# The last group of a convolution and router kernel, sent through its tail channel by channel

## The chip, the core and the metric

One core of a Trainium2 chip runs the whole program. The metric is device time in microseconds (us) of one execution. Each kernel is run several times, and its median is compared.

## The reference

For 128 batches, 64 channels and 1024 positions:

```python
# causal convolution of each channel with its own filter K (from 64 complex modes), plus a skip term, cut by length
y = irfft(rfft(x, 2*L) * rfft(K, 2*L))[..., :L] + x * D[:, None]
z = y * (arange(L) < length[:, None])[:, None, :]
# z as 128*64 tokens of 1024 features
logits = z @ router_weight.T + router_bias            # 64 experts
scores = softmax(logits)
w = scores kept at the 8 largest, 0 elsewhere
out = x + z * w.sum(-1) + w @ expert_bias
```

## The kernel before

The 64 channels are handled as 32 groups of two (`G = 32`, `j` = 0 or 1 within the group). Positions lie on the 128 partitions in 8 chunks (`NC`), and a tile `zs` holds 8 chunks x 2 channels x 128 batches. `half` is chunks 0 to 3 or 4 to 7 (`HALF = 4`). A group goes through these steps, and each engine runs its own list in a fixed order, tied to the others by semaphores alone:

- **TensorE, `convolve(g, it, k, j, half)`** (L797 to L825): Toeplitz blocks of the filter times `u_hi` and `u_lo` (the input split into two reduced-precision parts) into the PSUM tiles `y0`, `y1`: 12 matmuls for `half` 0 and 24 for `half` 1.
- **VectorE, `masked`** (L635): `y` times the length mask into `zs`; four per group, counted by `z_half`.
- **TensorE, `logits`** (L827, matmuls on L836), **ScalarE** adds the bias and copies (L439), **TensorE, `tokens`** (L841) transposes so that tokens lie on partitions, **VectorE, `add_logits` and `top`** (L649 to L663): sum of the two halves, the 8 largest values, the negated maximum `neg_max`, the matches; **ScalarE** exponentials (L447); **VectorE, `weigh`** (L666 to L678) makes `weight2`.
- **TensorE, `weights`** (L849) transposes back, **ScalarE** copies to `weight_t` (L433), **VectorE, `low_weights`** (L683) makes its low part, **TensorE, `weight_sums`** (L859, matmul on L866) and **`bias`** (L869, matmuls on L882 and L884) give the weight sum `bank_s` and the mixed expert bias `bias_p`.
- **VectorE, `scale` and `mix`** (L690, L699) apply both to `zs`, a half at a time; **GpSimd, `residual`** (L334) adds `x`; the SP queue stores the group.

Groups are staggered. While TensorE convolves group g, it computes the logits of group g-1 and the weight sum and bias of group g-2, between the four calls of `convolve`. After the last convolution of group 31 nothing is left to convolve, and the rest runs bare, in this order on TensorE (L920 to L928): the logits of 31, sum and bias of 30, tokens of 31, the rest of the bias of 30, weights of 31, sum and bias of 31. The last of all is VectorE's `last_residual` (L702), and then the two stores of L291, one a half.

What sets the order is nothing but the text of each engine's list:

```python
            run(pe, group, G)

            logits(G - 1, UNROLL - 1)
            weight_sums(G - 2)
            bias(G - 2, 0)
            tokens(G - 1)
            bias(G - 2, 1)
            weights(G - 1)
            weight_sums(G - 1)
            bias(G - 1, 0)
            bias(G - 1, 1)
```

Of the kernel before, what the change touches and what calls it, by code (L numbers as in the profile page):

```python
# [33 lines left out]
P = 128  # L34
# [28 lines left out]
def build(nc, x, x_rev, lens, modes, d_skip, router, router_bias, expert_bias, steps, offsets, l_index,  # L63
          identity, out):
    ctx = ExitStack()
    with ctx:
# [41 lines left out]
        weight_t = sb("weight_t", [P, 2 * B], F32R)  # L108

# [35 lines left out]
        filter_p = bank_s[0:NA, 256:384]  # L145

# [53 lines left out]
        last_final = sem("last_final")  # L200
# [12 lines left out]

        def bias_in(g, half):

            if isinstance(g, int) and g >= G - 2 and half == 1:
                return y[g % 2][:, :, :].rearrange("p (t q j) b -> p t q (j b)", t=2, q=2)
            return bias_p[:, :, :, :]
# [7 lines left out]
        def _(sp):  # L226
# [72 lines left out]
        def _(pool):  # L299
# [66 lines left out]
            def group(g, it, k):  # L366
# [4 lines left out]
                if there(g - 2) and there(g - 1):  # L371
                    residual(g - 2, it, k - 2, 1)

            run(pool, group, G + 2)


        @block.scalar
        def _(act):
# [74 lines left out]
            run(act, group, G + 2)  # L453
# [3 lines left out]
        def _(dve):  # L457
# [235 lines left out]
            def mix(g, k, half):  # L693
# [5 lines left out]
                nc.vector.tensor_tensor(zv, zv, bias_in(g, half).rearrange("p t q n -> p q t n"), ALU.add)\  # L699
                  .then_inc(mixed, 1)  # L700

            def last_residual():  # L702

                cs = slice(HALF, NC)
                dve.wait_ge(x_loaded[(G - 1) % 2], 16 * (G // 2))
                dve.wait_ge(mixed, 2 * G)
                nc.vector.tensor_tensor(zs[(G - 1) % 4][:, cs, :, :], zs[(G - 1) % 4][:, cs, :, :],
                                        xs[(G - 1) % 2][:, cs, :, :], ALU.add).then_inc(last_final, 1)
# [49 lines left out]
            run(dve, group, G)  # L758

            low_weights(G - 2)  # L760
            scale(G - 2, UNROLL - 2, 0)
            mix(G - 2, UNROLL - 2, 0)
            add_logits(G - 1)
            top(G - 1)
            scale(G - 2, UNROLL - 2, 1)
            weigh(G - 1)
            mix(G - 2, UNROLL - 2, 1)
            low_weights(G - 1)
            for half in range(2):
                scale(G - 1, UNROLL - 1, half)  # L770
# [207 lines left out]
```

## Time and profile before

| What | us |
|---|---|
| Median of 3 runs (632.29 to 633.89) | 633.73 |
| The profiled execution, whole | 632.95 |
| Its span, first to last instruction | 631.1 |
| TensorE busy (share of the span) | 594.4 (94%) |
| VectorE busy | 527.6 (84%) |
| GpSimd busy | 208.3 (33%) |
| ScalarE busy | 154.8 (25%) |

The span is what the trace shows; the execution's own time is 1.85 us longer. Busy shares are means over the whole program. In the page's 40 slices (15.8 us each) TensorE is at nine tenths or more from the third slice to the 38th, and at 8 and 2 tenths in the last two, so the last 23 us differ from the rest.

### The profile page before, as it was taken

Reading aid. Unit: us, or ns where it says so; the run is one execution under the profiler, and the core shown is the slowest. Engines: PE = TensorE matmul, PEld = TensorE weight load, DVE = VectorE, ACT = ScalarE, POOL = GpSimd, SP = SyncE. Lnnn points to the kernel's source line nnn. Section 1 sums busy time; section 2 is a strip of 40 time slices with the busy share of each in tenths; the row PEclk is TensorE's granted clock in tenths of the full one; section 3 lists DMA queues with packets and bytes.
Section 4 is the critical chain, followed back from the end, with each engine's and each line's share of the span. In section 5 each row is a group of like instructions: output and inputs, shape, how many; then the busy total and the mean of one; then the engine's idle time right before and its main releaser. Section 6 shows DMA issues by size and latency. Waiting matters only on the chain.

```text
span 631.1 us, 10683 instructions
## 1 busy us (share of the span) xinstructions
PE 594.4 (94%) x3758; PEld 496.6 (79%) x3758; DVE 527.6 (84%) x892; ACT 154.8 (25%) x302; POOL 208.3 (33%) x116
## 2 busy tenths in 40 slices
PE   0599999999999999999999999999999999999982
PEld 0488888888888888888888888888888888888862
DVE  7886987899798988889878997889879897877676
ACT  4122322142202422223121422114212240221110
POOL 3350325313633135233352226331261333312223
PEclk9989999999999999999999999999999999999996
DMA  6467756778876777788777778877777787685733
GB/s 213 153 233 280 271 206 233 282 294 327 331 285 268 268 264 286 298 332 306 269 270 262 279 296 320 331 266 267 264 269 293 309 332 287 229 311 208 304 133 133
DMA packets 35940, 169.80 MB, mean 269 GB/s; under 512 B 5842, under 2 KB 6866, under 8 KB 23762
## 3 DMA queue, kind: packets, MB, share of 16 engines
q1 hardware_dynamic: 35922, 169.56, 71.4%
q8 instruction: 11, 0.18, 0.1%
q14 instruction: 7, 0.06, 0.0%
HBM read 135.40 MB, written 34.14 MB: 269 GB/s over the span
## 4 chain that ended last, share of the span: by engine, by line
PE 92%; DVE 5%; issue 1%; POOL 1%; DMA 0%; ACT 0%; DVEq 0%
PE y L823 68%; PE bank_t L836 10%; PE bias_p L882 5%; PE bias_p L884 5%; PE bank_s L790 2%; PE bank_s L866 2%; PE bank_t L855 1%; PE bank_t L845 1%; DVE cx L473 1%; DVE cx L467 1%; DVE cx L470 0%; DVE zs L690 0%; DVE zs L699 0%; POOL ph L318 0%; DMA md<-in_modes 0%
## 5 line engine op out<-in xcount | busy, mean ns | idle before, releaser
L823 PE MATMUL y<-u_hi,toe 128*128 128x512 f32 (+3 forms) x1536 | 413.3, 346 | 1.0 <-DMA toe<-filters 1.0
L823 PEld LDWEIGHTS y<-u_hi,toe 128*128 128x128 f32 x1536 | 270.9, 189 | 24.6 <-DMA toe<-filters 2.0
L334 POOL TENSOR_TENSOR zs<-zs,xs 128x1024 f32<-128x1024 f32 x63 | 151.8, 2409 | 394.0 <-DVE zs L699 394.0
L823 PE MATMUL y<-u_lo,toe 128*128 128x512 f32 (+3 forms) x768 | 265.8, 355 | 0.0
L823 PEld LDWEIGHTS y<-u_lo,toe 128*128 128x128 f32 x768 | 145.3, 189 | 16.2
L641 DVE TENSOR_TENSOR zs<-y,mask 128x512 f32<-128x512 f32 x128 | 87.8, 687 | 77.3 <-PE y L823 76.7
L690 DVE TENSOR_TENSOR zs<-zs,bank_s 128x1024 f32<-128x1024 f32 x64 | 77.4, 1209 | 4.6 <-PE bank_s L866 4.6
L676 DVE TENSOR_TENSOR weight<-kept,rsum 128x256 f32<-128x256 f32 x32 | 76.2, 2381 | 1.1
L699 DVE TENSOR_TENSOR zs<-zs,bias_p 128x1024 f32<-128x1024 f32 x62 | 75.4, 1216 | 1.6 <-PE bias_p L884 0.6
L631 DVE TENSOR_TENSOR u_lo<-us,u_hi 128x2048 fp32r<-128x2048 f32 x32 | 75.6, 2363 | 0.0
L447 ACT ACTIVATE escore<-token,neg_max 128x64 f32<-128x64 f32 x64 | 21.8, 341 | 206.9 <-DVE neg_max L659 206.9
L882 PE MATMUL bias_p<-weight_t,ebt_hi 128*128 128x256 f32 x248 | 64.0, 292 | 0.0
L836 PE MATMUL bank_t<-zs,rwt 128*64 128x256 f32 x512 | 62.3, 385 | 1.1 <-DVE weight_t L683 1.1
L384 ACT ACTIVATE u_hi<-us 128x2048 fp32r<-128x2048 f32 x32 | 60.9, 1904 | 4.7 <-PE y L823 4.7
L884 PE MATMUL bias_p<-weight_t,ebt_lo 128*128 128x256 f32 x248 | 61.4, 281 | 0.0
L836 PEld LDWEIGHTS bank_t<-zs,rwt 128*64 128x64 f32 x512 | 34.1, 136 | 26.0 <-issue 11.0
L433 ACT ACTIVATE weight_t<-bank_t 128x256 fp32r<-128x256 f32 x32 | 12.3, 385 | 149.5 <-PE bank_t L855 149.5
L884 PEld LDWEIGHTS bias_p<-weight_t,ebt_lo 128*128 128x128 f32 x248 | 47.3, 191 | 0.0
L882 PEld LDWEIGHTS bias_p<-weight_t,ebt_hi 128*128 128x128 f32 x248 | 47.3, 191 | 0.0
L790 PE MATMUL bank_s<-tab_v,tab_w 128*16 128x64 f32 x128 | 14.5, 223 | 21.7 <-DVE tab_w L516 21.7
L790 PEld LDWEIGHTS bank_s<-tab_v,tab_w 128*16 128x16 f32 x128 | 7.4, 94 | 32.7 <-issue 30.7
L439 ACT ACTIVATE logit_t<-bank_t,rbias 128x256 f32<-128x256 f32 x32 | 15.2, 476 | 52.5 <-PE bank_t L836 52.5
(89 smaller groups left out, 389.7 us busy)
## 6 DMA issues: line engine op xcount, KB each, us to landing
toe<-filters SPq DMA_DIRECT2D x63, 1024.0 KB, 7.4
us<-in_x_rev SPq DMA_DIRECT2D x32, 1024.0 KB, 13.7
xs<-in_x SPq DMA_DIRECT2D x32, 1024.0 KB, 12.1
out_dram<-zs SPq DMA_DIRECT2D x31, 1024.0 KB, 10.2
out_dram<-zs SPq DMA_DIRECT2D x2, 512.0 KB, 2.7
ebt<-in_expert_bias SPq DMA_DIRECT2D x1, 512.0 KB, 5.3
filters<-k_parts SPq DMA_DIRECT2D x32, 16.0 KB, 1.5
toe<-filters SPq DMA_DIRECT2D x1, 512.0 KB, 5.4
```

What stands on the lines that cost most here:

```text
L334: nc.gpsimd.tensor_tensor(zs[k % 4][:, cs, :, :], zs[k % 4][:, cs, :, :], xs[k % 2][:, cs, :, :], ALU.add).then_inc(final, 1)
L384: nc.scalar.activation(u_hi[k % 2][:, :, :, :], us[k % 2][:, :, :, :], ACT.Copy)\
L631: nc.vector.tensor_tensor(u_lo[k % 2][:, :, :, :], us[k % 2][:, :, :, :], u_hi[k % 2][:, :, :, :].bitcast(F32), ALU.subtract)\
L641: nc.vector.tensor_tensor(zs[k][:, cs, j, :], y[j][:, cs, :], mask[:, cs, :], ALU.mult)\
L676: nc.vector.tensor_tensor(weight2[:, :, :, :], kept[:, :, :].unsqueeze(2).broadcast_to([P, 2, 2, E]), rsum[:, :].unsqueeze(2).unsqueeze(3) ...
L690: nc.vector.tensor_tensor(zv, zv, wsum_p.unsqueeze(1).broadcast_to([P, HALF, 2 * B]), ALU.mult)\
L699: nc.vector.tensor_tensor(zv, zv, bias_in(g, half).rearrange("p t q n -> p q t n"), ALU.add)\
L790: nc.tensor.matmul(filter_p[:, j * NI:(j + 1) * NI], tab_w[:, hb, :], tab_v[:, hb, :], start=True, stop=False)
L823: ins = nc.tensor.matmul(y[j][:, lo:hi, :], toe[slot][:, part, d * P:(d + 1) * P], u[:, lo - d:hi - d, j, :], start=(n == 0), stop=(n == l ...
L836: ins = nc.tensor.matmul(logit_p[odd * E:(odd + 1) * E, :], rwt[:, 2 * q + odd, :], zs[k % 4][:, 2 * q + odd, :, :], start=(q == 0), stop= ...
L882: nc.tensor.matmul(bias_in(g, half)[:, odd, q, :], ebt_hi[:, cols], weight_t[:, :], start=True, stop=False)
L884: ins = nc.tensor.matmul(bias_in(g, half)[:, odd, q, :], ebt_lo[:, cols], weight_t[:, :], start=False, stop=True)
```

## The change

It concerns group 31 and the last steps of groups 29 and 30. Everything up to the end of group 30's convolutions keeps its order on all engines.

1. **TensorE, groups ahead.** `convolve` takes `begin` and `end`, so that a call can be cut in pieces. Sum and bias of 29 and the logits and tokens of 30 go between pieces of group 31's first channel; the weights of 30 after matmul 18 of its second call; sum and bias of 30 go ahead of and into the last call of `convolve`.
2. **By channel.** Group 31 has functions of its own (`last_logits(j)`, `last_tokens(j)`, `last_weights(j)`, `last_weight_sum(j)`, `last_bias(j, half)` on TensorE, and their partners on ScalarE and VectorE), each for one channel with 128 columns instead of 256. Channel 0's logits are computed ahead of the last call of `convolve`, its tokens after three matmuls of it. Channel 0 borrows the PSUM tile `y0` for logits, weights and bias; `bias_in` and its detour are gone.
3. **The residual of 31.** For channel 1, `place_x` writes `x` into `y1` by a matmul with the identity and the bias is added on top. For channel 0, GpSimd adds it. VectorE's `last_residual` is gone.
4. **GpSimd waits.** Residual 29 half 1 waits for the weights of 30, residual 30 for those of channel 0 of 31, and residual 31 for those of channel 1.
5. **VectorE** ends with scale and mix of channel 1 by half, chunks 4 to 7 first, and the stores follow in that order.

```diff
+        last_logit_p = (y[0][:, 0, :], bank_t[:, 0:128])
+        last_weight_p = (y[0][:, 1, :], bank_t[:, 256:384])
+        last_wsum_p = (bank_s[:, 0:128], bank_t[:, 384:512])
...
             run(sp, group, G + 2)
-            for half in range(2):
-                if half:
-                    sp.wait_ge(last_final, 1)
-                else:
-                    sp.wait_ge(final, 2 * G - 1)
+            for half in (1, 0):
                 cs = slice(half * HALF, (half + 1) * HALF)
+                sp.wait_ge(final, 2 * G - half)
+                sp.wait_ge(mixed, 2 * G + 1 - half)
...
-            run(pool, group, G + 2)
+            run(pool, group, G - 1)
+
+            residual(G - 3, G // UNROLL - 1, 1, 0)
+            pool.wait_ge(weights_ready, G - 1)
+            residual(G - 3, G // UNROLL - 1, 1, 1)
+            pool.wait_ge(weights_ready, G)
+            residual(G - 2, G // UNROLL - 1, 2, 0)
+            residual(G - 2, G // UNROLL - 1, 2, 1)
+
+            pool.wait_ge(weights_ready, G + 1)
+            pool.wait_ge(x_loaded[(G - 1) % 2], 16 * (G // 2))
+            pool.wait_ge(mixed, 2 * G - 1)
+            for half in (1, 0):
+                cs = slice(half * HALF, (half + 1) * HALF)
+                nc.gpsimd.tensor_tensor(zs[(G - 1) % 4][:, cs, 0, :], zs[(G - 1) % 4][:, cs, 0, :],
+                                        xs[(G - 1) % 2][:, cs, 0, :], ALU.add).then_inc(final, 1)
...
-            run(dve, group, G)
-
+            run(dve, group, G - 1)
+
+            last = (G - 1, G // UNROLL - 1, UNROLL - 1)
+            low_weights(G - 3)
+            scale(G - 3, UNROLL - 3, 0)
+            mix(G - 3, UNROLL - 3, 0)
+            masked(*last, 0, 0)
+            scale(G - 3, UNROLL - 3, 1)
+            add_logits(G - 2)
+            top(G - 2)
+            mix(G - 3, UNROLL - 3, 1)
+            weigh(G - 2)
             low_weights(G - 2)
+            masked(*last, 0, 1)
+            masked(*last, 1, 0)
             scale(G - 2, UNROLL - 2, 0)
             mix(G - 2, UNROLL - 2, 0)
-            add_logits(G - 1)
-            top(G - 1)
+            last_add_logits(0)
+            last_top(0)
             scale(G - 2, UNROLL - 2, 1)
-            weigh(G - 1)
+            last_weigh(0)
             mix(G - 2, UNROLL - 2, 1)
-            low_weights(G - 1)
-            for half in range(2):
-                scale(G - 1, UNROLL - 1, half)
-                mix(G - 1, UNROLL - 1, half)
-            last_residual()
+            masked(*last, 1, 1)
+            last_low_weights(0)
+            last_scale(0, 0, NC)
+            last_add_logits(1)
+            last_top(1)
+            last_mix(0, 0, NC, 1)
+            last_weigh(1)
+            last_low_weights(1)
+
+            last_scale(1, HALF, NC)
+            last_mix(1, HALF, NC, 2)
+            last_scale(1, 0, HALF)
+            last_mix(1, 0, HALF, 3)
...
-                for n, (d, p) in enumerate(work):
+                for n, (d, p) in list(enumerate(work))[begin:end]:
...
-            run(pe, group, G)
-
-            logits(G - 1, UNROLL - 1)
+            run(pe, group, G - 1)
...
+            def place_x():
+
+                pe.wait_ge(x_loaded[(G - 1) % 2], 16 * (G // 2))
+                pe.wait_ge(z_half, 4 * G)
+                for half in range(2):
+                    cs = slice(half * HALF, (half + 1) * HALF)
+                    ins = nc.tensor.matmul(y[1][:, cs, :], ident[:, :], xs[(G - 1) % 2][:, cs, 1, :], start=True,
+                                           stop=False)
+                ins.then_inc(x_placed, 1)
...
+            last = (G - 1, G // UNROLL - 1, UNROLL - 1)
+            convolve(*last, 0, 0, end=6)
+            weight_sums(G - 3)
+            bias(G - 3, 0)
+            convolve(*last, 0, 0, begin=6)
+            logits(G - 2, UNROLL - 2)
+            bias(G - 3, 1)
+            tokens(G - 2)
+            convolve(*last, 0, 1, end=18)
+            weights(G - 2)
+            convolve(*last, 0, 1, begin=18)
+            convolve(*last, 1, 0)
             weight_sums(G - 2)
             bias(G - 2, 0)
-            tokens(G - 1)
+            last_logits(0)
+            convolve(*last, 1, 1, end=3)
+            last_tokens(0)
             bias(G - 2, 1)
-            weights(G - 1)
-            weight_sums(G - 1)
-            bias(G - 1, 0)
-            bias(G - 1, 1)
+            convolve(*last, 1, 1, begin=3)
+            last_weights(0)
+            last_logits(1)
+            last_weight_sum(0)
+            last_tokens(1)
+            last_bias(0, 0)
+            last_bias(0, 1)
+            place_x()
+            last_weights(1)
+            last_weight_sum(1)
+            last_bias(1, 1)
+            last_bias(1, 0)
```

TensorE where the last call of `convolve` (channel 1, `half` 1, into `y1`) ends and the tail begins, before:

```order
L823 MATMUL y1<-u_lo1,toe3 128x512
L823 MATMUL y1<-u_hi1,toe3 128x512
L855 MATMUL bank_t<-ident,weight2 128x128 x2
L836 MATMUL bank_t<-zs3,rwt 64x256 x8
L866 MATMUL bank_s<-weight_t,ones 128x256
L882 MATMUL bias_p<-weight_t,ebt_hi 128x256
L884 MATMUL bias_p<-weight_t,ebt_lo 128x256
```

TensorE, with the change, where that call begins:

```order
L989 MATMUL bias_p<-weight_t,ebt_lo 128x256
L1033 MATMUL y0<-zs3,rwt 64x128 x8
L930 MATMUL y1<-u_hi1,toe3 128x512 x2
L930 MATMUL y1<-u_lo1,toe3 128x512
L1041 MATMUL y0<-ident,logit_t 128x128
L987 MATMUL bias_p<-weight_t,ebt_hi 128x256
L989 MATMUL bias_p<-weight_t,ebt_lo 128x256
```

and where it ends:

```order
L930 MATMUL y1<-u_hi1,toe3 128x512
L1048 MATMUL y0<-ident,weight2 128x128
L1033 MATMUL bank_t<-zs3,rwt 64x128 x8
L1056 MATMUL bank_s<-weight_last,ones 128x128
L1041 MATMUL bank_t<-ident,logit_t 128x128
L1075 MATMUL y0<-weight_last,ebt_hi 128x128
L1077 MATMUL y0<-weight_last,ebt_lo 128x128
```

The logits of channel 0 (`y0<-zs3,rwt`, 128 columns) and sum and bias of group 30 (`bias_p<-weight_t`) now stand ahead of and inside that call, and only channel 1's logits (`bank_t<-zs3,rwt`) behind it.

VectorE from the last `masked` (`zs3<-y1,mask`; `zs2` is group 30, `zs3` group 31), before:

```order
L641 TENSOR_TENSOR zs3<-y1,mask 128x4x128 x2
L683 TENSOR_TENSOR weight_t<-bank_t,weight_t 64x256
L690 TENSOR_TENSOR zs2<-zs2,bank_s 128x1024
L699 TENSOR_TENSOR zs2<-zs2,bias_p 128x1024
L649 TENSOR_REDUCE token<-bank_t 128x128
L657 MAX top8<-token 128x8 x2
L659 TENSOR_SCALAR neg_max<-top8 128x2
L662 MATCH_REPLACE dropped<-top8,token 128x64 x2
L690 TENSOR_TENSOR zs2<-zs2,bank_s 128x1024
L668 RECIPROCAL rsum<-esum 128x2
L671 SCALAR_TENSOR_TENSOR kept<-dropped,escore 128x128
L676 TENSOR_TENSOR weight2<-kept,rsum 128x256
```

VectorE from the last `masked` on, with the change:

```order
L680 TENSOR_TENSOR zs3<-y1,mask 128x4x128
L779 TENSOR_TENSOR weight_last<-y0,weight_last 64x128
L786 TENSOR_TENSOR zs3<-zs3,bank_s 128x8x128
L746 TENSOR_REDUCE token<-bank_t 128x64
L753 MAX top8<-token 128x8
L755 TENSOR_SCALAR neg_max<-top8 128x1
L757 MATCH_REPLACE dropped<-top8,token 128x64
L794 TENSOR_TENSOR zs3<-zs3,y0 128x8x128
L763 RECIPROCAL rsum<-esum 128x1
L766 SCALAR_TENSOR_TENSOR kept<-dropped,escore 128x64
L771 TENSOR_TENSOR weight2<-kept,rsum 128x128
L779 TENSOR_TENSOR weight_last<-bank_t,weight_last 64x128
```

Both channels' top-8 work and all of group 30's scale and mix stood behind the last `masked`; with the change only channel 1's top-8 work and group 31's own scale and mix do.

## Rows read from the trace of the kernel before

**Rows 1.** Page, part 4: chain that ended last, by engine.

```profile
PE 92%; DVE 5%; issue 1%; POOL 1%; DMA 0%; ACT 0%; DVEq 0%
```

**Rows 2.** Windows: us, busy us (x count) by engine, granted clock, DMA share, GB/s.

```profile
607.90:613.60 5.70, 4.58 (x37) 3.54 (x35) 3.16 (x4) 0.86 (x2) 0.00 (x0) 1.00 0.81 277
613.60:618.80 5.20, 0.00 (x1) 0.01 (x1) 5.03 (x14) 0.77 (x4) 2.34 (x1) 1.00 0.00 0
618.80:627.90 9.10, 4.65 (x19) 3.98 (x19) 7.52 (x7) 0.38 (x1) 4.73 (x2) 0.50 0.33 136
627.90:631.10 3.20, 0.00 (x0) 0.00 (x0) 0.00 (x0) 0.00 (x0) 0.00 (x0) 0.50 0.67 269
```

**Rows 3.** Timeline: start, us, engine, line; TensorE at the last group's start.

```profile
590.25 0.65 PE L823 MATMUL y<-u_hi,toe 128*128 128x512 f32 x2
...
591.33 0.34 PE L823 MATMUL y<-u_hi,toe 128*128 128x256 f32 x2
```

**Rows 4.** Timeline, VectorE's low-weight step there.

```profile
591.04 0.43 DVE L683 TENSOR_TENSOR weight_t<-bank_t,weight_t 64x256 fp32r<-64x256 f32 x1
```

**Rows 5.** Timeline, TensorE from its last convolution on.

```profile
607.00 0.28 PE L823 MATMUL y<-u_lo,toe 128*128 128x128 f32 x1
607.11 0.27 PE L823 MATMUL y<-u_hi,toe 128*128 128x128 f32 x1
...
607.50 0.39 PE L823 MATMUL y<-u_hi,toe 128*128 128x512 f32 x1
607.73 0.38 PE L855 MATMUL bank_t<-ident,weight 128*128 128x128 f32 x2
609.23 1.95 PE L836 MATMUL bank_t<-zs,rwt 128*64 128x256 f32 x16 [1.12 <-DVE weight_t L683]
611.10 0.39 PE L866 MATMUL bank_s<-weight_t,ones 128*128 128x256 f32 x1
611.33 0.28 PE L882 MATMUL bias_p<-weight_t,ebt_hi 128*128 128x256 f32 x1
...
612.27 0.38 PE L845 MATMUL bank_t<-ident,logit_t 128*128 128x128 f32 x2
```

**Rows 6.** Timeline, TensorE in the tail, after its idle time.

```profile
618.80 0.68 PE L855 MATMUL bank_t<-ident,weight 128*128 128x128 f32 x2 [5.20 <-DVE weight L676]
620.51 0.55 PE L866 MATMUL bank_s<-weight_t,ones 128*128 128x256 f32 x1 [1.03 <-DVE weight_t L683]
620.86 0.41 PE L882 MATMUL bias_p<-weight_t,ebt_hi 128*128 128x256 f32 x1
621.07 0.41 PE L884 MATMUL bias_p<-weight_t,ebt_lo 128*128 128x256 f32 x1
```

**Rows 7.** Timeline, VectorE in the last group's convolutions.

```profile
600.83 0.41 DVE L649 TENSOR_REDUCE token<-bank_t 128x128 f32<-128x256 f32 x1
...
602.20 1.21 DVE L699 TENSOR_TENSOR zs<-zs,bias_p 128x1024 f32<-128x1024 f32 x1
...
603.71 2.52 DVE L676 TENSOR_TENSOR weight<-kept,rsum 128x256 f32<-128x256 f32 x1
```

**Rows 8.** Timeline, VectorE in the tail.

```profile
607.93 0.69 DVE L641 TENSOR_TENSOR zs<-y,mask 128x512 f32<-128x512 f32 x1 [1.10 <-PE y L823]
...
611.53 1.22 DVE L690 TENSOR_TENSOR zs<-zs,bank_s 128x1024 f32<-128x1024 f32 x1 [2.45 <-PE bank_s L866]
...
614.83 1.68 DVE L659 TENSOR_SCALAR neg_max<-top 128x2 f32<-128x2 f32 x1
...
618.32 0.42 DVE L676 TENSOR_TENSOR weight<-kept,rsum 128x256 f32<-128x256 f32 x1
...
626.59 1.23 DVE L707 TENSOR_TENSOR zs<-zs,xs 128x1024 f32<-128x1024 f32 x1
```

**Rows 9.** Timeline, ScalarE's copy of the last weights.

```profile
619.52 0.38 ACT L433 ACTIVATE weight_t<-bank_t 128x256 fp32r<-128x256 f32 x1 [2.20 <-PE bank_t L855]
```

**Rows 10.** Timeline, GpSimd's residual in the tail.

```profile
614.15 2.34 POOL L334 TENSOR_TENSOR zs<-zs,xs 128x1024 f32<-128x1024 f32 x1 [8.20 <-DVE zs L699]
```

More of the change, by code:

```diff
@@ L451, in group, with last_logits, last_scores, last_weights @@
                     round_filter(g + 2)
-            run(act, group, G + 2)
+            run(act, group, G)
+            def last_logits(j):
+                act.wait_ge(logits_mm, G + j)
+                nc.scalar.activation(logit_t[:, j * B:(j + 1) * B], last_logit_p[j], ACT.Identity, bias=rbias[:, 0:1])\
+                  .then_inc(logit_t_ready, 1)
+            def last_scores(j):
+                act.wait_ge(max_step, 3 * (G - 1) + 2 * j + 2)
+                nc.scalar.activation(escore[:, j, :], token[:, j, :], ACT.Exp, bias=neg_max[:, j:j + 1],
+                                     accum_out=esum[:, j:j + 1]).then_inc(exp_done, 1)
+            def last_weights(j):
+                act.wait_ge(weight_mm, G + j)
+                nc.scalar.activation(weight_last[:, j * B:(j + 1) * B], last_weight_p[j], ACT.Copy)\
+                  .then_inc(weight_hi_ready, 1)
+            act.wait_ge(weight_mm, G - 1)
+            act.wait_ge(bias_mm, 2 * (G - 2))
+            nc.scalar.activation(weight_t[:, :], weight_p, ACT.Copy).then_inc(weight_hi_ready, 1)
+            last_logits(0)
+            last_scores(0)
+            last_weights(0)
+            last_logits(1)
+            last_scores(1)
+            last_weights(1)
         @block.vector
@@ L872, in bias @@
                     pe.wait_ge(expert_lo_ready, 1)
-                if isinstance(g, int) and g >= G - 2 and half == 1:
-                    pe.wait_ge(z_half, 4 * G)
-                elif not (isinstance(g, int) and g == 0 and half == 0):
+                if not (isinstance(g, int) and g == 0 and half == 0):
                     pe.wait_ge(mixed, 2 * g + half)
@@ new lines, in last_tokens, with last_weights @@
+            def last_tokens(j):
+                pe.wait_ge(logit_t_ready, G + j)
+                nc.tensor.transpose(last_logit_p[j], logit_t[:, j * B:(j + 1) * B], ident[:, :])\
+                  .then_inc(token_mm, 1)
+            def last_weights(j):
+                pe.wait_ge(weights_ready, G + j)
+                pe.wait_ge(token_ready, G + j)
+                nc.tensor.transpose(last_weight_p[j], weight2[:, j, :, :].rearrange("p t e -> p (t e)"), ident[:, :])\
+                  .then_inc(weight_mm, 1)
@@ new lines, in last_bias @@
+            def last_bias(j, half):
+                pe.wait_ge(weight_t_ready, G + j)
+                cols = slice(j * B, (j + 1) * B)
+                chunks = range(half * HALF, (half + 1) * HALF)
+                for n, c in enumerate(chunks):
+                    nc.tensor.matmul(y[j][:, c, :], ebt_hi[:, bass.ts(c, P)], weight_last[:, cols],
+                                     start=(j == 0 and n == 0), stop=False)
+                    ins = nc.tensor.matmul(y[j][:, c, :], ebt_lo[:, bass.ts(c, P)], weight_last[:, cols],
+                                           start=False, stop=(n == HALF - 1))
+                if j or half:
+                    ins.then_inc(bias_mm, 1)
```

104 lines of the change are left out of this document (79 added, 25 removed).

## The prediction

> **What bounds the kernel now.** I read the page first: TensorE makes up 92% of the chain that ended last [rows 1]. So wherever there is something to convolve, time goes only by taking work from TensorE or a wait out of its list, and this change does neither. Then I read windows over the end, because the last slices fall off. From 607.9 us on [rows 2] TensorE has 4.58 of 5.70 us, then nothing for 5.20 us, then 4.65 of 9.10 us at half the granted clock (0.50, the 1.2 GHz level), then nothing. VectorE has 5.03 of 5.20 and 7.52 of 9.10 us: the tail is bound by VectorE's list and the hand-overs around it. Last I read the timeline of each engine there. The last convolution matmul starts at 607.50 and its stream ends at 607.73 [rows 5]; VectorE's last operation starts at 626.59 and takes 1.23, so it ends at 627.82 [rows 8]; the span ends at 631.10 [rows 2]. The time from 607.73 falls into 20.09 us of tail and 3.28 us for the last store. The change trades tail for a longer TensorE stream.
>
> **Part 1: what is put ahead of the last convolution's end.** Group 30's logits and group 29's sum and bias were inside group 31 already and only shift. New ahead of 607.73 are:
> - weight sum of 30: 0.23 (611.10 to 611.33 [rows 5]);
> - bias of 30, two calls of 8 matmuls: 8 take 0.94 (611.33 to 612.27), so 1.88;
> - logits of channel 0. Before, 16 records of 256 columns (fp32 is recorded twice an instruction) take 1.87, 0.117 each. With 128 columns no row shows it. Half, 0.06, is the lower end; 0.117 the upper. Two 128-column matmuls of another kind stand 0.11 apart (607.00, 607.11 [rows 5]), so a narrow matmul does not cost half. Their weights have 128 columns, those here 64, so I take 0.09: 1.44, between 0.94 and 1.87;
> - three transposes (tokens of channel 0, weights of 30): 0.2;
> - a new wait. The weight sum of 29 now comes after six matmuls, at 591.33 [rows 3]; the low weights it needs end at 591.47 [rows 4], and a hand-over from VectorE to TensorE takes about 0.18 (609.23 less 607.93, 0.69 and 0.43 [rows 4, 5, 8]): 0.3. Behind it the whole convolution waits.
>
> Sum 4.05: the last convolution ends at 611.8. I find no other wait, but two margins are thin. The weights of 30 should be ready near 600.4 and TensorE should ask near 600.6. The second bias call of 30 waits for a mix that should end near 606.8, and is asked for near 607.05.
>
> The rule that speaks for other prices here is in the Trainium skill, "TensorE: Matmul & The Clock Gate", section "Back-to-back issue gap": 128-column matmuls with a weight load each run at about 81 ns. This case's row has 110 ns for such a pair. By 81 ns both logits steps lose 0.14 each and a small wait below goes: an estimate 0.4 us shorter than mine.
>
> **Part 2: the tail with the change,** from the last convolution's end: 0.20 to the masking and 0.69 for it [rows 8]; 0.18 hand-over; logits of channel 1 1.44; weight sum to scale 0.43 (611.10 to 611.53 [rows 5, 8]); scale of channel 0, 1024 wide, 1.22; sum, maximum, negation and matches of channel 1: both channels took 1.37 (600.83 to 602.20 [rows 7]), half is 0.69, fixed costs remain, I take 0.9; 0.1 of waiting for channel 0's bias, whose 16 matmuls at 0.11 stand behind ScalarE's step; mix 1.22; reciprocal, keep, weigh 0.65 (0.30 from the mix's end at 603.41 to 603.71 [rows 7], then 0.42 [rows 8], halved in its width-dependent part); transpose, ScalarE copy, low part: before 1.71 (618.80 to 620.51 [rows 6], ScalarE's 0.38 within it [rows 9]) at the low clock and double width, now 1.15, between 0.85 and 1.71; 0.43 to the scale; four operations 512 wide at 0.69, 2.76. Sum 11.37 against 20.09: 8.72 saved.
>
> What went: group 30's scale and mix (four of 1.22), a channel of top-8 work, the residual on VectorE (1.23), and a collision. `neg_max` took 1.68 at 614.83 [rows 8] and ended with GpSimd's residual, which ran 614.15 to 616.49 [rows 10]; so did `weight2` inside the convolutions, 2.52 against 0.42 [rows 7, 8]. GpSimd's new waits keep it off. The residuals of 30 should run from 610.0 for twice 2.34, to 614.7, and channel 1's `neg_max` comes near 616.6: 1.9 us of cover. Without it up to 1.5 us come back.
>
> **What I cost at nothing.** `place_x`: four records of 512 columns, 0.94 at the logits' rate, 1.87 at double; it stands from 616.8, and the next transposes come at 618.8, so it lies under VectorE's mix. GpSimd's last two residuals: half of 2.34 each, from 618.8 to 621.2, under the last copies and scales; VectorE reads at most one SBUF operand there, and shows no stretching beside GpSimd in such steps before. SP: the store of 30 is now asked for at 614.7 and not behind 622, so it is gone when 31's first half leaves near 621.8; the last half leaves with VectorE's last operation. The 3.28 us of the last store stay. The load of x for 31 waits for the residual of 29, now done near 602.9 against 605.95, and has some 13 us.
>
> **Sum.** 8.72 less 4.05 is 4.67. Span 631.1 to 626.4; the profiled execution's 632.95 to 628.3. The median of the runs shown is 0.78 above that execution; by it the answer is 629.1. I take the middle, **628.7 us**.
>
> **The rivals.**
> - *The low clock returns* (0.14). Before, TensorE idled 5.20 us and came back at 0.50, with bias matmuls 0.21 apart (620.86, 621.07 [rows 6]). Now it idles some 1.1 us, works on two transposes, then idles 1.1 more. After 1.12 us of idling the clock held at 1.00 [rows 2, 5], which speaks against. If it falls, the 16 last bias matmuls cost 3.4 and not 1.8, and the mixes wait for them: 1.7 us more, 630.4. In the Trainium skill, "TensorE: Matmul & The Clock Gate", section "What's actually happening", the slow clock is the default and sustained activity lifts it; the trace agrees with 0.50 behind the long idle time.
> - *A weigh step is late and the convolution waits for it* (0.12). TensorE's list is in order, and the weights of 30 have a margin of 0.2. If a residual runs into `neg_max` or `weight2` of 30, 2.1 us (2.52 less 0.42) go to TensorE: 630.8. Against: residual 29 half 0 should end near 596.9, and that `neg_max` comes near 598.
> - *Narrow matmuls and narrow VectorE steps at half price* (0.10): 0.5 for each logits step, 0.4 in the narrow steps: 627.3.
> - *Slower: the clock falls inside the last group* (0.04). Place: the new waits at 591.3 and 607. Price: at half clock the stream runs 1.8 times as long (0.21 against 0.117). From 607 on that is 4.7 us of stream, 3.8 more, and 2.7 in the tail: 635.2. From 591.3 on, some 644. It decides from where about six us of stream run slow. Against it: the waits are of 0.3 us, and one of 1.12 did no harm.
>
> **How the numbers follow.** The forecast has 0.60. Its bounds: logits prices -1.0 to +0.9, the copy chain -0.3 to +0.6, the other waits up to +1. Range 627.0 to 631.2, which takes in the first three rivals. About 0.3% (1.9 us) is what a measurement can tell from no change. Everything but the slower case and the worst sum of lateness and clock is over 1.9 us below 633.73: faster 0.92, same 0.05, slower 0.03.
>
> **What would show it.** Last convolution matmul near 611.6, masking 0.2 behind, no idle time of TensorE over 0.5 us inside group 31; `neg_max` at 0.17 and `weight2` at 0.3 to 0.42 from group 30 on; granted clock 1.00 behind channel 1's weights; 11 to 12 us from the last convolution to VectorE's last operation, 3.3 us behind it. I am wrong if the last convolution ends behind 613, if a VectorE step is stretched beside GpSimd, or if the last store takes longer.

## The result, and the profile after

| | before | with the change |
|---|---|---|
| median, us | 633.31 (632.29 to 633.89, 4 runs) | 627.87 (627.66 to 628.96, 4 runs) |
| the profiled execution, us | 632.95 | 628.96 |
| its span, us | 631.1 | 627.1 |
| TensorE / VectorE busy, us | 594.4 / 527.6 | 597.9 / 523.8 |

The ratio is 0.9919, with a 95% interval of 0.9907 to 0.9932: 5.1 us less by the ratio, 5.4 by the medians. The two profiled spans differ by only 4.0 us, because the profiled execution of the changed kernel loses 1.0 us where both kernels are alike: group 31's first matmul starts at 591.24 us where it started at 590.25 [rows 3], and GpSimd's operations are later by the same 1.0 us already at 77 us into the program. So I compare traces by two stretches. The **stream** goes from the start of group 31's first matmul to the last convolution matmul's start plus 0.23, its spacing. The **tail** goes from there to the end of VectorE's last operation.

| | stream | tail | both | last store |
|---|---|---|---|---|
| before | 17.48 | 20.08 | 37.56 | 3.27 |
| with the change | 21.80 | 10.84 | 32.64 | 3.25 |

4.92 us are gained in these two. First the windows over the end (us, busy us by engine as in [rows 2], granted clock, DMA share, GB/s):

```profile
612.00:618.00 6.00, 5.12 (x46) 4.17 (x45) 3.26 (x9) 1.09 (x4) 3.41 (x2) 1.00 0.31 130
618.00:623.80 5.80, 3.82 (x22) 2.43 (x20) 4.31 (x9) 0.28 (x1) 2.50 (x2) 1.00 0.17 70
623.80:627.10 3.30, 0.00 (x0) 0.00 (x0) 0.08 (x1) 0.00 (x0) 0.00 (x0) 0.59 0.69 277
```

TensorE works 5.12 of 6.00 and 3.82 of 5.80 us, and the clock stays at 1.00 where it was 0.50 [rows 2]. No stretch is empty until the last store.

TensorE's timeline, at the places of [rows 3, 5, 6]:

```profile
591.24 0.65 PE L930 MATMUL y<-u_hi,toe 128*128 128x512 f32 x2
...
592.19 0.28 PE L930 MATMUL y<-u_lo,toe 128*128 128x256 f32 x1
592.60 0.36 PE L974 MATMUL bank_s<-weight_t,ones 128*128 128x256 f32 x1
...
605.83 1.09 PE L1033 MATMUL y<-zs,rwt 128*64 128x128 f32 x16
606.85 0.73 PE L930 MATMUL y<-u_hi,toe 128*128 128x512 f32 x2
...
607.66 0.27 PE L1041 MATMUL y<-ident,logit_t 128*128 128x128 f32 x1
608.01 0.38 PE L987 MATMUL bias_p<-weight_t,ebt_hi 128*128 128x256 f32 x1
...
612.81 0.39 PE L930 MATMUL y<-u_hi,toe 128*128 128x512 f32 x1
...
613.99 1.09 PE L1033 MATMUL bank_t<-zs,rwt 128*64 128x128 f32 x16 [0.67 <-DVE zs L680]
...
617.45 1.93 PE L1065 MATMUL y<-xs,ident 128*128 128x512 f32 x4
619.52 0.33 PE L1048 MATMUL bank_t<-ident,weight 128*128 128x128 f32 x1
620.54 0.33 PE L1056 MATMUL bank_t<-weight_last,ones 128*128 128x128 f32 x1 [0.70 <-DVE weight_last L779]
620.71 0.28 PE L1075 MATMUL y<-weight_last,ebt_hi 128*128 128x128 f32 x1
620.82 0.28 PE L1077 MATMUL y<-weight_last,ebt_lo 128*128 128x128 f32 x1
```

There are two new waits in the stream: from 592.19 plus 0.12 to 592.60, and from 607.66 plus about 0.08 to 608.01. The narrow logits take 1.02 us (605.83 to 606.85) where the wide ones took 1.87. The narrow bias matmuls stand 0.11 apart (620.71, 620.82), the two identity matmuls, four records, take 1.93 us to 619.38, and the transpose at 619.52 comes right behind.

VectorE's timeline at the places of [rows 7, 8], then GpSimd's:

```profile
599.02 0.17 DVE L698 TENSOR_SCALAR neg_max<-top 128x2 f32<-128x2 f32 x1
...
600.99 0.43 DVE L715 TENSOR_TENSOR weight<-kept,rsum 128x256 f32<-128x256 f32 x1
...
615.38 1.22 DVE L786 TENSOR_TENSOR zs<-zs,bank_s 128x1024 f32<-128x1024 f32 x1 [1.12 <-PE bank_s L1056]
...
617.17 0.15 DVE L755 TENSOR_SCALAR neg_max<-top 128x1 f32<-128x1 f32 x1
...
619.17 0.29 DVE L771 TENSOR_TENSOR weight<-kept,rsum 128x128 f32<-128x128 f32 x1
620.20 0.29 DVE L779 TENSOR_TENSOR weight_last<-bank_t,weight_last 64x128 fp32r<-64x128 f32 x1 [0.73 <-ACT weight_last L481]
620.91 0.69 DVE L786 TENSOR_TENSOR zs<-zs,bank_t 128x512 f32<-128x512 f32 x1 [0.42 <-PE bank_t L1056]
...
623.19 0.69 DVE L794 TENSOR_TENSOR zs<-zs,y 128x512 f32<-128x512 f32 x1
```

```profile
610.70 4.71 POOL L331 TENSOR_TENSOR zs<-zs,xs 128x1024 f32<-128x1024 f32 x2 [6.81 <-DVE weight L771]
619.55 2.50 POOL L384 TENSOR_TENSOR zs<-zs,xs 128x512 f32<-128x512 f32 x2 [4.14 <-DVE weight L771]
```

`neg_max` takes 0.17 and 0.15 and `weight2` 0.43 and 0.29: no VectorE step runs into a residual. GpSimd's last one ends at 622.05, ahead of VectorE's last operation (623.19 to 623.88). VectorE still waits in the tail: 1.12, 0.73 and 0.42 us are the longest, and 0.27 us lie ahead of its mix at 621.87, for channel 1's bias.

### The profile page after: what moved, and what is told of

It is laid out like the page before. It is cut to its first block, busy times and chain, and to the rows that moved or that the text cites. A ratio compares the mean times of both kernels' runs of the same rounds, so it can differ in the third digit from the quotient of the medians.

```text
span 627.1 us, 10771 instructions
## 1 busy us (share of the span) xinstructions
PE 597.9 (95%) x3795; PEld 498.6 (80%) x3795; DVE 523.8 (84%) x899; ACT 155.4 (25%) x304; POOL 208.8 (33%) x117
## 4 chain that ended last, share of the span: by engine, by line
PE 93%; DVE 5%; POOL 1%; issue 0%; DMA 0%; ACT 0%; DVEq 0%
PE y L930 68%; PE bank_t L944 9%; PE bias_p L987 5%; PE bias_p L989 5%; PE bank_s L896 2%; PE bank_s L974 2%; PE bank_t L953 1%; PE bank_t L963 1%; DVE cx L512 1%; DVE cx L506 1%; DVE cx L509 0%; DVE zs L794 0%; POOL ph L315 0%; DMA md<-in_modes 0%; DVE ph L529 0%
## 5 line engine op out<-in xcount | busy, mean ns | idle before, releaser
L331 POOL TENSOR_TENSOR zs<-zs,xs 128x1024 f32<-128x1024 f32 x62 | 149.5, 2412 | 385.4 <-DVE zs L738 375.1
L729 DVE TENSOR_TENSOR zs<-zs,bank_s 128x1024 f32<-128x1024 f32 x62 | 74.9, 1209 | 0.5 <-PE bank_s L974 0.5
L715 DVE TENSOR_TENSOR weight<-kept,rsum 128x256 f32<-128x256 f32 x31 | 73.7, 2376 | 1.1
L944 PE MATMUL bank_t<-zs,rwt 128*64 128x256 f32 x496 | 60.4, 385 | 0.0
```

The costliest lines, as they stand in the source:

```text
L331: nc.gpsimd.tensor_tensor(zs[k % 4][:, cs, :, :], zs[k % 4][:, cs, :, :], xs[k % 2][:, cs, :, :], ALU.add).then_inc(final, 1)
L715: nc.vector.tensor_tensor(weight2[:, :, :, :], kept[:, :, :].unsqueeze(2).broadcast_to([P, 2, 2, E]), rsum[:, :].unsqueeze(2).unsqueeze(3) ...
L729: nc.vector.tensor_tensor(zv, zv, wsum_p.unsqueeze(1).broadcast_to([P, HALF, 2 * B]), ALU.mult)\
L944: ins = nc.tensor.matmul(logit_p[odd * E:(odd + 1) * E, :], rwt[:, 2 * q + odd, :], zs[k % 4][:, 2 * q + odd, :, :], start=(q == 0), stop= ...
```

## The experiments

Each is against the kernel before on the same chip. All stretches come from one profile each. The start of group 31 scatters between 589.5 and 591.3 us over them without a difference ahead of it, so parts are told by stretches and not by ratios. Where two kernels have the same stream, the stretches agree closely: 21.79 to 21.82 us in the changed kernel, e4, e5 and e8, and 17.48 both in the kernel before and in e2.

| run | ratio [95%] | stream | tail | both |
|---|---|---|---|---|
| e1_no_holds | 0.9986 [0.9975, 0.9997] | 23.74 | 12.73 | 36.47 |
| e2_holds_alone | 0.9974 [0.9965, 0.9983] | 17.48 | 18.58 | 36.06 |
| e3_ahead_alone | 0.9976 [0.9967, 0.9985] | 20.45 | 15.75 | 36.20 |
| e4_place_twice | 0.9939 [0.9925, 0.9952] | 21.82 | 12.20 | 34.02 |
| e5_x_on_vector | 0.9971 [0.9962, 0.9980] | 21.81 | 13.39 | 35.20 |
| e6_later_cuts | 0.9917 [0.9904, 0.9931] | 21.16 | 10.84 | 32.00 |
| e7_sum_early | 0.9896 [0.9881, 0.9911] | 22.02 | 9.23 | 31.25 |
| e8_x_on_vector_busy | 0.9945 [0.9932, 0.9959] | 21.79 | 12.43 | 34.22 |
| e9_both | 0.9902 [0.9888, 0.9916] | 21.38 | 9.23 | 30.62 |
| e10_small_store | 0.9902 [0.9887, 0.9917] | 21.38 | 9.48 | 30.86 |
| e11_split_alone | 0.9986 [0.9975, 0.9997] | 19.46 | 17.08 | 36.55 |

### GpSimd's waits: e1 and e2

e1_no_holds is the changed kernel without GpSimd's three waits for weights:

```diff
-            pool.wait_ge(weights_ready, G - 1)
...
-            pool.wait_ge(weights_ready, G)
...
-            pool.wait_ge(weights_ready, G + 1)
```

> The changed kernel without GpSimd's three waits for weights. Theory (the waits keep GpSimd off VectorE's small steps, and those steps stand on the path): the residual of 29 half 1 starts right behind its mix and holds up weight2 of 30 for about 2.1 us, which the convolution then waits for; the residual of 30 half 0 stretches channel 0's neg_max by about 1.9 us, mostly covered; the residual of 31 stretches channel 1's reciprocal-to-weight steps by 1.2 to 2.4 us. From group 31's first matmul to VectorE's last operation 3 to 5 us more than the changed kernel's 32.64 us, so most of the 4.9 us gained there is lost, ratio to the kernel before 0.997 to 1.000. Rival (the small steps are covered by TensorE's own work and by waits for ScalarE): at most 0.5 us more.

Stream and tail together are 3.83 us longer than in the changed kernel: 1.94 in the stream, 1.89 in the tail. VectorE, GpSimd and TensorE of e1_no_holds, each from its timeline:

```profile
599.84 2.49 DVE L712 TENSOR_TENSOR weight<-kept,rsum 128x256 f32<-128x256 f32 x1
...
619.97 1.32 DVE L768 TENSOR_TENSOR weight<-kept,rsum 128x128 f32<-128x128 f32 x1
```

```profile
599.69 2.36 POOL L331 TENSOR_TENSOR zs<-zs,xs 128x1024 f32<-128x1024 f32 x1 [2.85 <-DVE zs L735]
...
619.88 2.53 POOL L381 TENSOR_TENSOR zs<-zs,xs 128x512 f32<-128x512 f32 x2 [4.52 <-DVE zs L791]
```

```profile
602.39 0.44 PE L960 MATMUL bank_t<-ident,weight 128*128 128x128 f32 x2 [1.74 <-DVE weight L712]
...
621.35 0.33 PE L1045 MATMUL bank_t<-ident,weight 128*128 128x128 f32 x1 [1.17 <-DVE weight L768]
...
623.00 0.42 PE L1072 MATMUL y<-weight_last,ebt_hi 128*128 128x128 f32 x1
623.22 0.42 PE L1074 MATMUL y<-weight_last,ebt_lo 128*128 128x128 f32 x1
```

`weight2` of 30 takes 2.49 us beside the residual of 599.69 to 602.05. TensorE idles 1.74 us at 602.39 ahead of its transposes, and the convolution behind them waits too: that is nearly all of the 1.94. Channel 1's `weight2` takes 1.32 us and not 0.29, beside the residual of 31 that starts at 619.88. TensorE then idles 1.17 us at 621.35, and from 623.0 on its matmuls stand 0.21 apart: the clock falls, and VectorE waits 0.74 and 0.42 us for the bias where it waited 0.27 and nothing. With the 1.03 of `weight2` that is the 1.89. Channel 0's `neg_max` was not hit (0.15); its `kept` step was, 0.50 for 0.21. The theory holds but for that `neg_max`. Without its waits for weights, the change would keep 1.1 of its 4.9 us.

e2_holds_alone puts such waits into the kernel before, and nothing else:

```diff
-            run(pool, group, G + 2)
+            run(pool, group, G - 1)
+            residual(G - 3, G // UNROLL - 1, 1, 0)
+            pool.wait_ge(weights_ready, G - 1)
+            residual(G - 3, G // UNROLL - 1, 1, 1)
+            pool.wait_ge(weights_ready, G)
+            residual(G - 2, G // UNROLL - 1, 2, 0)
+            residual(G - 2, G // UNROLL - 1, 2, 1)
+            residual(G - 1, G // UNROLL - 1, 3, 0)
```

> The kernel before with GpSimd's waits alone (residual of 29 half 1 behind the weights of 30, residual of 30 behind the weights of 31). Theory: neg_max of 31 takes 0.17 and not 1.68 us, and the tail behind the last convolution is 1.5 us shorter (20.09 to 18.6), ratio near 0.9976; weight2 of 30 falls from 2.52 to 0.42 without moving the end, since the convolution is not waiting for it. Rival: the later residuals of 30 run into the last residual on VectorE and give it back, under 0.3 us.

Against the kernel before, the tail is 1.50 us shorter and the stream the same to 0.01: that is the collision of `neg_max` [rows 8, 10]. `weight2` of 30 falls to 0.42 us as well, and this moves nothing, as no matmul of the convolution waits for it in the order before.

### The two halves of the change alone: e3 and e11

e3_ahead_alone moves sum and bias of 30 ahead and keeps both channels of 31 together. This is TensorE's list at the end, against the kernel before; VectorE's steps of 29 and 30 moved with it, and GpSimd waits for the weights of 30:

```diff
-            run(pe, group, G)
-
-            logits(G - 1, UNROLL - 1)
+            run(pe, group, G - 1)
...
+            convolve(*last, 1, 0)
             weight_sums(G - 2)
             bias(G - 2, 0)
+            convolve(*last, 1, 1, end=9)
+            bias(G - 2, 1)
+            convolve(*last, 1, 1, begin=9)
+            logits(G - 1, UNROLL - 1)
             tokens(G - 1)
-            bias(G - 2, 1)
```

> The kernel before with sum and bias of 30 inside group 31's convolutions and VectorE's steps of 29 and 30 moved with them, group 31 still with both channels together, VectorE's last residual kept. Theory (both parts give something): the last convolution ends about 2.7 us later than before, the tail takes about 14.6 and not 20.1 us, so 2.8 us less in all, ratio near 0.9956, and 2.1 us more than the changed kernel. Rival A (the gain is moving group 30 ahead): as fast as the changed kernel within 0.7 us. Rival B (the gain is the split by channel): under 1 us less than before.

The sum was missed by 1.4 us: 36.20, 1.36 less than before. That is less than GpSimd's waits alone give (1.50), though here too no residual meets `neg_max`, which takes 0.17. The stream is 2.97 longer, the tail 4.33 shorter. VectorE and TensorE of e3_ahead_alone:

```profile
614.91 0.42 DVE L655 TENSOR_REDUCE token<-bank_t 128x128 f32<-128x256 f32 x1 [3.05 <-PE bank_t L865]
```

```profile
617.71 0.69 PE L875 MATMUL bank_t<-ident,weight 128*128 128x128 f32 x2 [2.83 <-DVE weight L682]
...
619.77 0.41 PE L902 MATMUL bias_p<-weight_t,ebt_hi 128*128 128x256 f32 x1
619.98 0.41 PE L904 MATMUL bias_p<-weight_t,ebt_lo 128*128 128x256 f32 x1
```

VectorE idles 3.05 us in front of the token sums, for logits, ScalarE's copy and transposes. Before, group 30's scale and mix stood in that gap. Moved ahead, they leave it open, and TensorE idles 2.83 us, with the clock at the lower level behind it (0.21 from bias to bias).

e11_split_alone is the changed kernel with group 30's sum and bias on TensorE, and its scale and mix on VectorE, behind the last convolution again:

```diff
             convolve(*last, 1, 0)
-            weight_sums(G - 2)
-            bias(G - 2, 0)
             last_logits(0)
...
             last_logits(1)
+            weight_sums(G - 2)
+            bias(G - 2, 0)
+            last_tokens(1)
+            bias(G - 2, 1)
             last_weight_sum(0)
-            last_tokens(1)
             last_bias(0, 0)
             last_bias(0, 1)
+            last_weights(1)
             place_x()
-            last_weights(1)
```

> The changed kernel with sum, bias, scale and mix of group 30 behind the last convolution as before; channel 0's logits, tokens and weights stay ahead. Theory (both parts are needed): TensorE's stream 2.4 us shorter than the changed kernel's (21.80 to 19.4), the tail longer by VectorE's four operations of 1.2 us less what fits into its gaps, 10.84 to 14.5, together 33.9 us, 1.3 us more than the changed kernel's 32.64. Rival A (the split by channel is all): within 0.3 us of the changed kernel. Rival B (group 30's move is all): near the 37.56 us of the kernel before.

Missed again: 36.55, 1.01 less than before and not 3.7. The stream is as expected, but the tail 2.6 longer. TensorE's second bias call of 30 waits 1.51 us for a mix, the clock is at 0.50 from 617.3 on, and the residual of 30 (615.75, 2.37 us) stretches channel 1's `kept` step to 0.59. And `place_x`, which this edit puts behind channel 1's transpose, stands in the way at the lower clock:

```profile
621.59 3.13 PE L1065 MATMUL y<-xs,ident 128*128 128x512 f32 x4
```

```profile
624.82 0.69 DVE L786 TENSOR_TENSOR zs<-zs,bank_t 128x512 f32<-128x512 f32 x1 [1.60 <-PE bank_t L1056]
```

The weight sum behind it starts at 624.16, and VectorE waits 1.60 us for it where it waits 0.42 in the changed kernel. So e11 carries a cost of its own, and the split by channel may be worth more than this run shows. No run divides the 2.6 between these causes.

The two halves alone give 1.36 (with the collision gone) and 1.01, the whole 4.92, so by these runs they are not addends. The reading that fits VectorE's gaps is that splitting by channel gives the tail work to fill its gaps with, and moving group 30 ahead takes away the work that would have queued behind them. As e11 has the faults above, this is argued and not shown.

### x by TensorE: e4, e5 and e8

e4_place_twice adds to the end of `place_x` in the changed kernel:

```diff
                 ins.then_inc(x_placed, 1)
+                pe.wait_ge(mixed, 2 * (G - 1))
+                for half in range(2):
+                    cs = slice(half * HALF, (half + 1) * HALF)
+                    nc.tensor.matmul(bias_p[:, half, :, :].rearrange("p q n -> p (q n)"), ident[:, :],
+                                     xs[(G - 1) % 2][:, cs, 1, :], start=True, stop=True)
```

These two matmuls (four records) write the bias's buffer, which nobody reads any more.

> The changed kernel with the two identity matmuls done a second time into bias_p, which nobody reads. In the changed kernel the first two end at 619.38 and the transpose behind them, which waits for VectorE's weights until 619.46, starts at 619.52. Theory (their cover is used up, 0.1 us is left): 1.8 us more from group 31's first matmul to VectorE's last operation (32.64 to 34.4). Rival (the cover of over 1 us that I forecast): at most 0.9 us more.

Stream and tail take 1.38 us more than in the changed kernel. TensorE of e4_place_twice:

```profile
615.77 1.93 PE L1065 MATMUL y<-xs,ident 128*128 128x512 f32 x4
617.54 1.88 PE L1071 MATMUL bias_p<-xs,ident 128*128 128x512 f32 x4
619.25 0.27 PE L1048 MATMUL bank_t<-ident,weight 128*128 128x128 f32 x1
```

The second pair occupies TensorE for 1.71 us (617.54 to 619.25), so the spacing, not the recorded 1.93, is its price, 0.43 a record. Of the 1.71, 0.33 were covered: more than the 0.1 I had read off the ends, less than the over 1 us I had forecast.

e5_x_on_vector takes `place_x` out and lets VectorE add channel 1's `x` in two operations of 512 behind the two mixes; the stores wait for these:

```diff
-            place_x()
...
             last_mix(1, HALF, NC, 2)
+            last_x(HALF, NC, 2)
             last_scale(1, 0, HALF)
             last_mix(1, 0, HALF, 3)
+            last_x(0, HALF, 3)
```

> The changed kernel with the residual of channel 1 added by VectorE, two operations of 512, and no identity matmuls. Theory: two operations of 0.69 stand on the path, 1.4 us more (32.64 to 34.0), and TensorE idles from 617.5 to 619.5. If that longer idle time lets the granted clock fall, the last sum and bias cost up to 1.7 us more on top. Rival (the last store or GpSimd's residual sets the end): under 0.5 us more.

It takes 2.56 us more than the changed kernel. TensorE of e5_x_on_vector:

```profile
618.43 0.33 PE L1057 MATMUL bank_t<-ident,weight 128*128 128x128 f32 x1 [1.91 <-DVE weight L771]
619.46 0.47 PE L1065 MATMUL bank_t<-weight_last,ones 128*128 128x128 f32 x1 [0.70 <-DVE weight_last L779]
619.73 0.42 PE L1084 MATMUL y<-weight_last,ebt_hi 128*128 128x128 f32 x1
619.95 0.42 PE L1086 MATMUL y<-weight_last,ebt_lo 128*128 128x128 f32 x1
```

After 1.91 us of idling, one transpose and 0.70 more, the bias matmuls stand 0.21 apart. To part the clock from VectorE's work, e8_x_on_vector_busy is e5 with two matmuls without a reader (`keep_busy`) where `place_x` was:

```diff
             last_bias(0, 1)
+            keep_busy()
             last_weights(1)
```

> Channel 1's residual on VectorE as in e5_x_on_vector, and where the identity matmuls stood, two fp32 matmuls of 512 columns whose result nobody reads. Theory (of the 2.56 us that e5 lost, 1.4 are VectorE's two operations and 1.2 the granted clock, which fell to 0.50 after 1.91 us of idling): the clock stays at 1.00 through the last bias, and from group 31's first matmul to VectorE's last operation it takes 34.0 us (changed kernel 32.64, e5 35.20). Rival (the fall has another cause, or the waits come from VectorE): 35.0 to 35.3 us as in e5.

34.22: the clock stays at 1.00 and 0.98 us of the 2.56 come back. The other 1.58 are VectorE's two operations (1.38) and their hand-overs. So `place_x` does two things, and only one of them is in its name: it takes 1.6 us off VectorE, and it keeps TensorE's clock at 1.00 for the last sum and bias.

### The cuts and the order of the tail: e6, e7 and e9

e6_later_cuts moves the two cuts at which TensorE waits:

```diff
-            convolve(*last, 0, 0, end=6)
+            convolve(*last, 0, 0, end=9)
...
             last_tokens(0)
+            convolve(*last, 1, 1, begin=3, end=5)
             bias(G - 2, 1)
-            convolve(*last, 1, 1, begin=3)
+            convolve(*last, 1, 1, begin=5)
```

> The changed kernel with two cuts in the convolutions moved: sum and bias of 29 behind nine matmuls and not six, the second bias of 30 behind five matmuls of the last call and not three. Theory: TensorE's two waits there, 0.29 us (592.31 to 592.60) and about 0.27 us (607.74 to 608.01), go, and the last convolution ends 0.5 us earlier after group 31's start (21.80 to 21.3), and so does the end. Rival: VectorE's mix of 30 is then late for the masking and takes it back, 0 to 0.2 us.

The stream is 0.64 shorter, a little more than the two waits (0.56), and the tail unchanged to 0.01: both waits were the stream's own.

e7_sum_early changes the order on VectorE and TensorE (GpSimd's last residuals and the stores wait for the halves of the mix accordingly):

```diff
             mix(G - 2, UNROLL - 2, 1)
+            last_low_weights(0)
             masked(*last, 1, 1)
-            last_low_weights(0)
             last_scale(0, 0, NC)
             last_add_logits(1)
             last_top(1)
-            last_mix(0, 0, NC, 1)
             last_weigh(1)
+            last_mix(0, HALF, NC, 1)
             last_low_weights(1)
+            last_mix(0, 0, HALF, 1)
...
+            convolve(*last, 1, 1, begin=3, end=12)
+            last_weights(0)
+            convolve(*last, 1, 1, begin=12, end=22)
+            last_weight_sum(0)
+            convolve(*last, 1, 1, begin=22)
+            place_x(0)
             last_logits(1)
...
             last_weights(1)
+            place_x(1)
```

> The changed kernel with channel 0's transpose, low part and weight sum inside the last convolution, its scale right behind the last masking, channel 1's weigh ahead of channel 0's mix, that mix cut in halves around channel 1's low part, and the identity matmuls split: half 0 behind the last convolution, half 1 behind channel 1's transpose. Theory (VectorE's queue behind the last masking bounds the tail, and it idles there 1.12, 0.73 and 0.42 us): the scale fills the first gap, the mix the others, and the end comes 1.2 to 1.5 us earlier (32.64 to 31.3), ratio near 0.990. Rival (the chain of hand-overs of channel 1 bounds it, not the queue): at most 0.5 us earlier.

31.25, 1.39 less than the changed kernel: 1.61 less in the tail and 0.22 more in the stream. VectorE of e7_sum_early:

```profile
612.42 0.69 DVE L680 TENSOR_TENSOR zs<-y,mask 128x512 f32<-128x512 f32 x1 [1.38 <-PE y L931]
613.03 1.21 DVE L786 TENSOR_TENSOR zs<-zs,bank_s 128x1024 f32<-128x1024 f32 x1
615.10 0.29 DVE L746 TENSOR_REDUCE token<-bank_t 128x64 f32<-128x128 f32 x1 [0.86 <-PE bank_t L1042]
...
616.95 0.68 DVE L794 TENSOR_TENSOR zs<-zs,y 128x512 f32<-128x512 f32 x1
617.76 0.30 DVE L779 TENSOR_TENSOR weight_last<-bank_t,weight_last 64x128 fp32r<-64x128 f32 x1
618.09 0.69 DVE L794 TENSOR_TENSOR zs<-zs,y 128x512 f32<-128x512 f32 x1
```

Channel 0's scale follows the masking at once, and the mix lies in two halves around the low part; 0.86 us of waiting remain ahead of the token sums. From the low part on VectorE has no gap over 0.1 us.

e9_both is e7_sum_early with e6's cuts:

```diff
-            convolve(*last, 0, 0, end=6)
+            convolve(*last, 0, 0, end=9)
...
+            convolve(*last, 1, 1, begin=3, end=5)
             bias(G - 2, 1)
-            convolve(*last, 1, 1, begin=3, end=12)
+            convolve(*last, 1, 1, begin=5, end=12)
```

> e7_sum_early with e6_later_cuts' two cuts. Theory (the first shortens the tail, the second TensorE's stream, and they are independent): 31.25 less 0.64, 30.6 us from group 31's first matmul to VectorE's last operation, ratio to the kernel before near 0.989. Rival (the later second bias of 30 makes VectorE's mix late for channel 0's low part and the masking): 31.0 to 31.2 us.

30.62, as the sum of both: they are independent. That is 2.02 us less than the changed kernel in these stretches, by one profile each. Its ratio, 0.9902 [0.9888, 0.9916], overlaps with the changed kernel's and with e7's, and so does e6's, so between these four the ratios decide nothing; against the kernel before, the interval of each lies below 1.

### A smaller last store: e10

e10_small_store is e9_both with the last half cut in two, and a store for each piece:

```diff
-            last_scale(1, 0, HALF)
-            last_mix(1, 0, HALF, 3)
+            last_scale(1, HALF // 2, HALF)
+            last_mix(1, HALF // 2, HALF, 3)
+            last_scale(1, 0, HALF // 2)
+            last_mix(1, 0, HALF // 2, 4)
```

> e9_both with the last half cut in two: scale and mix of chunks 2 and 3, then of 0 and 1, each stored by itself, so that the last store has 256 and not 512 KB. Theory (the 3.2 us behind VectorE's last operation are start, transfer at some 400 GB/s and completion, so 256 KB less save 0.65 us, and four operations of 256 for two of 512 cost 0.2 to 0.3 us): 0.3 to 0.5 us less in all than e9_both, the store's stretch 2.6 us. Rival (the transfer time is hidden, or the third issue costs as much as it saves): within 0.1 us of e9_both, the store's stretch still 3.2 us.

Neither: against e9_both, VectorE takes 0.24 more and the store's stretch grows from 3.25 to 3.66. The windows of e10_small_store around the end of VectorE's work (us, granted clock, DMA share, GB/s):

```profile
620.00:621.00 1.00, 1.00 0.63 254
621.00:623.00 2.00, 1.00 1.00 373
623.00:623.50 0.50, 0.84 0.30 98
623.50:624.70 1.20, 0.50 0.00 0
```

The DMA engines are full from 621 to 623 and empty for the last 1.2 us. The first half is issued at 619.56; from then on 1.05 MB have to go out at about 400 GB/s, 2.6 us, whatever their cutting. In e9_both the first half is issued at 619.49 and the engines are empty from 623.0 on; here they are from about 623.2 on. So what sets the end is the transfer that starts with the first store, not the size of the last. The rest of what e10 loses, some 0.5 us, lies behind the empty engines: about 1.0 us there, 1.5 here. Its cause is open.

## Why the prediction was right, and where its steps missed

The forecast was 628.7 us in a range of 627.0 to 631.2, and 627.87 was measured. Of the 0.83 between them, 0.25 are the sum's (4.92 for 4.67). The rest lies in the base, which is 633.31 and not 633.73 with a fourth run, and in the scatter ahead of group 31, for which I had no term. By its steps:

1. **The bound** (TensorE in the stream, VectorE's list and hand-overs in the tail): held. e6 moves the stream alone, e2 the tail alone, and e7 the tail by 1.61 with 0.22 in the stream.
2. **Part 1, forecast 4.05, measured 4.32.** The logits of channel 0 were over-sized, 1.44 for 1.02: they take 0.064 a record, close to my lower end of 0.06. I had raised it by a pair with 128-column weights (0.11), and that row does not tell the price of matmuls with 64-column weights. The wait at the first cut was sized right, 0.29 for 0.3. "I find no other wait" failed: the second bias of 30 waits 0.27, as its mix ends at 607.96, some 0.2 later than forecast against group 31's start (1.0 later in the trace's own time), and TensorE comes earlier by the shorter logits. e6 takes both waits away. The rest, some 0.4, is in starts behind a change of kind, about 0.1 each, such as the 0.57 us of two convolution matmuls at 606.85 where two take 0.46 further on.
3. **Part 2, forecast 11.37, measured 10.84.** That is below the 11 to 12 us that I had named as a sign. The same logits account for 0.42 of the 0.53. The last four operations take 2.97 for 2.76, as I had no wait for channel 1's bias (0.27). The other terms are within 0.15 each, most of them too large, and cancel this.
4. **`place_x` at nothing:** true of the end, but its size was near my upper bound of 1.87 (1.71 us by e4, not 0.94) and its cover 0.33 us, not 1.1. What I did not see is its second effect: without it the clock falls (e5, e8).
5. **The clock rival:** did not occur, for a reason I did not give. I argued that some 1.1 us of idling on either side of the transposes does no harm. e1 speaks against it: behind 1.17 us, one transpose and 0.70 more, the clock falls too, at 623.0. In the changed kernel only 0.14 us are left ahead of that transpose, because `place_x` takes nearly twice the 0.94 us that I gave it. So that the clock held is, as far as these traces tell, luck: one size that I had wrong saved the step. Without `place_x`, e5 shows the clock at 0.50. Its price was put at 1.7 us; e5 against e8 shows 0.98. In the Trainium skill, "TensorE: Matmul & The Clock Gate", section "What's actually happening", the slow clock is the default and activity releases it; e5 and e8, alike but for such activity, agree.
6. **The collisions:** the price, up to 1.5 us for `neg_max`, is e2's 1.50, but in the order before. The residuals of 30 ran 610.70 to 615.41 and `neg_max` came at 617.17: 1.76 us of cover, forecast 1.9. In the changed order it is not `neg_max` that the waits protect: in e1, without them, the residuals of 30 end at 615.36 and channel 1's `neg_max` (617.96) takes 0.15. What they protect is `weight2` of 30, 1.94 us of stream, which I had as a rival at 2.1, and channel 1's `weight2`, hit by the residual of 31. That collision I did not have; with the lower clock behind it, it makes the 1.89 us of tail. So the waits carry 3.83 of the 4.92 us, and "up to 1.5 us come back" was too small. In the Trainium skill, "SBUF — State Buffer", section "Who interferes with whom", a VectorE instruction with two SBUF inputs contends with a GpSimd one that reads SBUF, and the lock is exclusive; the trace agrees, with 2.49 and 1.32 us for `weight2` beside a residual.
7. **The last store unchanged:** 3.25 for 3.27, but I took it as a fixed cost behind the last operation. By e10 and e9 it is the rest of the transfer of the whole last group, and about 1 us behind it.
8. **Narrow matmuls of the bias:** 0.11 apart, as the row of the trace said. In the Trainium skill, "TensorE: Matmul & The Clock Gate", section "Back-to-back issue gap", such a pair has about 81 ns; the rows of both profiles decide against it here. **The rival of half prices** was true of the logits and not of the bias.

The gain came out 0.25 us too small, because the 0.53 by which part 2 was too large and the 0.27 by which part 1 was too small partly cancel.

Open: how e11's tail divides between the wait, the clock, the residual and `place_x`, and what the split by channel is worth without them; and the 0.5 us behind the empty DMA engines in e10.

## What to carry to other kernels

When a pipeline drains, look whether the steps of an earlier stage fill the hand-overs of the last one: moved ahead alone they left VectorE idle for 3.05 us and brought less than the waits beside them (e3). Look at the small steps of an engine that is held up by another's long operations, and hold these behind them: here it took three waits, worth 1.50 us in the order before and 3.83 in the new one, where more small steps stand on the path. Matmuls in an idle stretch of TensorE can be worth more than their result, as they also keep the clock of what follows (0.98 us here). And a step that "lies under" another has to be costed even so: its length decides how long its engine idles next to it.

## What was not expected of the hardware

- fp32 matmuls with 128-column weights take 0.43 us a record of 512 columns, two records an instruction (617.54 to 619.25 in e4), while those with 64-column weights, alternating between two column halves, take 0.117 for 256 and 0.064 for 128 columns.
- A 128-column matmul behind a 128-column weight load costs about the same (0.11 us) as one of 256 columns (0.117).
- Behind 1.91 us of idling, one transpose and 0.70 us more, the granted clock fell from 1.00 to 0.50 (e5), and behind 1.17, a transpose and 0.70 as well (e1); behind 0.67 us (613.99) and 0.70 us (620.54) of idling with steady work ahead it did not (the changed kernel).
